# Moving the context split, the sigmoids and the key stores in a largest-output pass, and the row statistics of a masked attention

**Trace summary.** One profiled execution on the slowest core, in us unless ns is written; L12 is line 12 of the kernel. 1 busy time (PEld: TensorE's weight loads), 2 busy tenths in 40 slices (PEclk: granted clock), 3 DMA queues, 4 the chain that ended last, 5 costly groups with the idle time before them and its releaser, 6 DMA issues. The chain is left out here.

```text
span 3608.4 us, 51546 instructions
## 1 busy us (share of the span) xinstructions
PE 3250.0 (90%) x17336; PEld 2772.8 (77%) x17336; DVE 1960.4 (54%) x3277; ACT 1554.8 (43%) x2947; POOL 841.9 (23%) x1152
## 2 busy tenths in 40 slices
PE   7999979999999987998996886995968999999998
PEld 6989878888888875886885565884756777877776
DVE  3245467777777763555887996553863222222221
ACT  3222266666666652334776775553642111111110
POOL 0000066666666650000000440001730000000000
PEclk9999999999999998999998898997988999999999
DMA  6577654545455425554666676443642100111000
GB/s 182 146 242 229 206 166 145 149 137 150 135 146 152 135 82 198 185 188 150 225 217 218 193 244 214 164 167 112 219 140 79 50 21 21 36 35 36 30 24 12
DMA packets 362213, 503.42 MB, mean 140 GB/s; under 512 B 48835, under 2 KB 227379, under 8 KB 358081
## 3 DMA queue, kind: packets, MB, share of 16 engines
q1 hardware_dynamic: 359130, 491.16, 43.4%
q0 software_dynamic: 2864, 9.42, 0.7%
HBM read 292.83 MB, written 174.08 MB: 129 GB/s over the span
## 5 line engine op out<-in xcount | busy, mean ns | idle before, releaser
L2506 DVE SCALAR_TENSOR_TENSOR lf_hT<-lf_hb,lf_hT 128x512 fp32r<-128x512 f32 x128 | 88.6, 692 | 618.8 <-ACT lf_hT L2571 617.2
L2571 ACT ACTIVATE lf_hT<-lf_hb 128x512 fp32r<-128x512 f32 x128 | 76.6, 599 | 685.2 <-PE lf_py L188 636.3
L769 POOL TENSOR_TENSOR at_prob<-at_prob,at_rec 128x308 f32<-128x308 f32 (+1 forms) x256 | 261.7, 1045 | 264.0 <-DVE at_rec L811 263.4
L904 ACT ACTIVATE at_prob<-at_sc,at_nm 128x77 f32<-128x77 f32 (+1 forms) x1024 | 293.5, 383 | 41.4 <-DVE at_nm L798 41.4
L798 DVE TENSOR_REDUCE at_nm<-at_sc 128x4 f32<-128x308 f32 (+1 forms) x256 | 164.7, 685 | 171.4 <-PE at_sc L958 171.1
L917 ACT ACTIVATE at_pT<-at_tp 128x1024 fp32r<-128x1024 f32 x128 | 131.6, 1028 | 200.8 <-PE at_tp L968 200.8
L186 PE MATMUL lf_hb<-lf_xT,lf_w 128*128 128x512 f32 x512 | 204.9, 400 | 0.0
L188 PE MATMUL lf_hb<-lf_xT,lf_w 128*128 128x512 f32 x512 | 203.7, 398 | 0.0
L187 PE MATMUL lf_hb<-lf_xT,lf_w 128*128 128x512 f32 x512 | 203.2, 397 | 0.0
L188 PE MATMUL lf_py<-lf_w,lf_hT 128*128 128x512 f32 x512 | 202.6, 396 | 0.0
L186 PE MATMUL lf_py<-lf_w,lf_hT 128*128 128x512 f32 x512 | 202.5, 395 | 0.0
(11 more groups left out here) (323 smaller groups left out, 9648.4 us busy)
## 6 DMA issues: line engine op xcount, KB each, us to landing
at_kr<-k_rows SPq DMA_DIRECT2D x256, 128.0 KB, 2.8
at_qs<-at_qst SPq DMA_DIRECT2D x512, 64.0 KB, 2.0
raw_gate<-pg_stage SPq DMA_DIRECT2D x96, 256.0 KB, 2.0
pu_rg<-raw_gate SPq DMA_DIRECT2D x96, 256.0 KB
raw_up<-pu_stage SPq DMA_DIRECT2D x96, 256.0 KB, 2.1
om_raw<-raw_up SPq DMA_DIRECT2D x48, 512.0 KB, 4.1
dn_raw<-raw_up SPq DMA_DIRECT2D x48, 512.0 KB, 3.8
xn_parts<-pr_xturned SPq DMA_DIRECT2D x32, 512.0 KB, 4.9
```

Of the source, the lines that this page charges most:

```text
L769: ins = pool.tensor_tensor(prob[:, i, :, lo:hi], prob[:, i, :, lo:hi], rec[:, z, g, :].unsqueeze(2).broadcast_to([P, 2 * NTE, hi - lo]), A ...
L904: ins = act.activation(prob[:, i, m, lo:hi], sc[n % 2][:, m, lo:hi], ACT.Exp, bias=nm[:, n % 2, g, m:m + 1])
L2506: dve.scalar_tensor_tensor(hT[:, i, 1, :], hb[i][:], 0.0, hT[:, i, 0, :].bitcast(F32), ALU.max, ALU.subtract).then_inc(h_done, 1)
```

**Timings so far.**

| what | before |
|---|---|
| median of 3 runs | 3605.62 us (3603.48 to 3608.56) |
| the profiled execution, its span | 3610.11 us, 3608.4 us |
| busy, whole span | TensorE 90%, VectorE 54%, ScalarE 43%, GpSimd 23% |
| largest-output pass: first and last load of a tile of it | 1961.1 us, 2185.8 us |
| 2100 to 2130 us, in that pass: busy us of 30 | TensorE 26.52, VectorE 28.30, ScalarE 23.33, GpSimd 12.84; DMA engines 0.71, 228 GB/s |
| 1800 to 1830 us, in the up pass: busy us of 30 | TensorE 30.00, VectorE 26.70, ScalarE 20.11; DMA engines 0.71, 230 GB/s |
| 2580 to 2610 us, in masked attention: busy us of 30 | TensorE 30.00, VectorE 28.18, ScalarE 21.20, GpSimd 22.28; DMA engines 0.81, 260 GB/s |

**Task.**

```python
x = act_qdq(x)                                        # 16 bit, scale from the largest value
up = act_qdq(x @ lpbq_dequant(w_up).T)
gate = act_qdq(x @ lpbq_dequant(w_gate).T)
sig = fixed_qdq_u16(jax.nn.sigmoid(gate))
gate = act_qdq(gate * sig)
o = act_qdq(gate * up)                                # needs the largest |gate * up| of all tokens
return o @ lpbq_dequant(w_down).T
...
qp = _proj(q, W1, b1, W2, b2)                         # q = layernorm(x), k = v1 = context
kp = _proj(k, W1, b1, W2, b2)
qk = jnp.einsum('bqd,bkd->bqk', qp, kp) * scale + mask
return jnp.einsum('bqk,bkd->bqd', jax.nn.softmax(qk, axis=-1), v1)
```

**Change tried.** In the largest-output pass all sigmoids are loaded instead of every other one being computed, so the up pass stores all of them. ScalarE copies a turned context tile from PSUM straight into its high part, and VectorE subtracts that from PSUM for the low part; GpSimd had done both from a copy. The key and bias stores are issued by ScalarE and the context loads by GpSimd, both formerly by SP; the keys have four buffers instead of two. In the down projection GpSimd raises a one to the power -0.5. In masked attention GpSimd makes the shift of the layer norm, the biases of the keys are split in two rows and go through DRAM into a matmul over two rows of the split type, and the small loads for the last layer are issued by SP. The diff, cut to its core:

```diff
-                        if gate is not None and j % 4 > 1:
+                        if gate is not None:
                             wait_alone(sp, sq_done, KF * c + j + 3, spacer_s)
                             sp.dma_start(sq_d[bass.ds(c, 1), :, j * CT:(j + 1) * CT].rearrange("a p n -> p (a n)"), sq[:, j % 2, :]
...
-                    if j % 4 < 2:
-                        dve.wait_ge(sq_stored[j % 2], 16 * (KF // 4) * c + 16 * (j // 4) + 16)
+                    dve.wait_ge(sq_stored[j % 2], 16 * (KF // 2) * c + 16 * (j // 2) + 16)
...
-        sig = ph.sb("sig", [P, SC])
...
-        craw = ph.sb("craw", [P, KD, S])
-        rout = ph.sb("rout", [P, 2, CT])
+        rout = ph.sb("rout", [P, KD, CT])
...
-                    if n % 2:
-                        if n >= 2:
-                            sp.wait_ge(prod_done, n - 1)
-                        sp.dma_start(sq[:, 1, :], part(sq_d, n // SUB, n % SUB)).then_inc(sq_ready, 16)
-
-                def load_context(x):
...
-                        load_context(0)
...
-                    if n == 6:
-                        load_context(1)
-                    if context_due(n + 1):
-                        load_context(context_due(n + 1))
-                    if keys_due(n - 3):
-                        store_keys(*keys_due(n - 3))
-                    if bias_due(n - 3) is not None:
-                        store_bias(bias_due(n - 3))
...
-                def sigmoid(n):
-                    if n >= 2:
-                        act.wait_ge(sq_done, n // 2)
-                    act.activation(sig[:], place(n), ACT.Sigmoid, scale=scal[:, S_G:S_G + 1]).then_inc(sig_ready, 1)
...
                 def context(x):
+                    c, lo = x // 2, x % 2 * S
                     act.wait_ge(c_full, x + 1)
-                    if x:
-                        act.wait_ge(c_low, x)
-                    act.activation(craw[:], ctp[:], ACT.Copy).then_inc(c_out, 1)
+                    if c >= 2:
+                        act.wait_ge(t_full, c - 1)
+                    if c == 1:
+                        act.wait_ge(gc_full, 1)
+                    act.activation(cT[c % 2][:, 0, :, lo:lo + S], ctp[:], ACT.Copy).then_inc(c_hi, 1)
 
                 def keys(c, i):
                     act.wait_ge(r_full, KD * c + i + 1)
                     if c == 0 and i == 0:
                         act.wait_ge(gc_out, 2)
                         act.wait_ge(gb_low, 1)
-                    if KD * c + i >= 2:
-                        act.wait_ge(r_stored[i % 2], 16 * (2 * c + i // 2))
-                    act.activation(rout[:, i % 2, :], rb[i][:], ACT.Identity, bias=gcol[:, i:i + 1]).then_inc(r_out, 1)
+                    if c:
+                        act.wait_ge(r_stored[i], 16 * c)
+                    act.activation(rout[:, i, :], rb[i][:], ACT.Identity, bias=gcol[:, i:i + 1]).then_inc(r_out, 1)
 
...
+                def store_keys(c, i):
+                    wait_alone(act, r_out, KD * c + i + 1, spacer)
+                    act.dma_start(keys_d[NB * c:NB * (c + 1), :, i, :].rearrange("b p s -> p b s"), rout[:, i, :].rearrange("p (b s) -> p b s", b=NB)
+                                  ).then_inc(r_stored[i], 16)
+
+                def store_bias(c):
+                    wait_alone(act, t_out, c + 1, spacer)
+                    act.dma_start(bias_d[c:c + 1, :], trow[:, c % 2, :]).then_inc(t_stored[c % 2], 16)
+
                 for n in range(N):
                     products(n)
-                    if n % 2 and n + 3 < N:
-                        sigmoid(n + 3)
...
+                    if keys_due(n - 1):
+                        store_keys(*keys_due(n - 1))
+                    if bias_due(n - 1) is not None:
+                        store_bias(bias_due(n - 1))
...
-                def rounded(n):
-                    dve.wait_ge(sig_ready, n // 2 + 1)
-                    if n >= 2:
-                        dve.wait_ge(prod_done, n - 1)
-                    dve.tensor_scalar(sq[:, 0, :], sig[:], SIGQ, SIGQ - 1, ALU.mult, ALU.min).then_inc(sq_done, 1)
-
                 def products(n):
                     s = n % 2
-                    if s:
-                        dve.wait_ge(sq_ready, 16 * (n // 2) + 16)
-                    else:
-                        dve.wait_ge(sq_done, n // 2 + 1)
+                    dve.wait_ge(sq_ready[s], 16 * (n // 2) + 16)
                     if n >= 2:
                         dve.wait_ge(gate_ready, n - 1)
                     dve.tensor_tensor(prod[:, s, :], place(n), sq[:, s, :], ALU.mult).then_inc(prod_done, 1)
+
+                def context_low(x):
+                    c, lo = x // 2, x % 2 * S
+                    dve.wait_ge(c_hi, x + 1)
+                    dve.tensor_tensor(cT[c % 2][:, 1, :, lo:lo + S], ctp[:], cT[c % 2][:, 0, :, lo:lo + S].bitcast(F32), ALU.subtract).then_inc(c_low, 1)
 
...
-                rounded(0)
                 products(0)
                 products(1)
                 for n in range(N):
-                    if n % 2 == 0 and n + 2 < N:
-                        rounded(n + 2)
                     outputs(n)
                     if n + 2 < N:
                         products(n + 2)
+                    if n == 4:
+                        context_low(0)
+                    if n == 10:
+                        context_low(1)
+                    if context_due(n - 1):
+                        context_low(context_due(n - 1))
...
-                def context(x):
-                    c, lo = x // 2, x % 2 * S
-                    pool.wait_ge(c_out, x + 1)
-                    if c >= 2:
-                        pool.wait_ge(t_full, c - 1)
-                    if c == 1:
-                        pool.wait_ge(gc_full, 1)
-                    pool.tensor_copy(cT[c % 2][:, 0, :, lo:lo + S], craw[:]).then_inc(c_hi, 1)
-                    pool.wait_ge(c_hi, x + 1)
-                    pool.tensor_tensor(cT[c % 2][:, 1, :, lo:lo + S], craw[:], cT[c % 2][:, 0, :, lo:lo + S].bitcast(F32), ALU.subtract).then_inc(c_low, 1)
-
+                def load_context(x):
+                    if x:
+                        pool.wait_ge(c_full, x)
+                    pool.dma_start(cin[:], ctx_in[x * S:(x + 1) * S, :].rearrange("(t p) d -> p t d", p=P)).then_inc(c_ready, 16)
+
+                load_context(0)
                 pool.memset(betas, 1.0).then_inc(cleared, 1)
...
-                    context(x)
+                    load_context(x)
...
-                        pe.wait_ge(c_out, x)
+                        pe.wait_ge(c_low, x)
...
+                pool.memset(one[:], 1.0).then_inc(one_made, 1)
+                pool.wait_ge(one_made, 1)
+                pool.tensor_tensor(one[:], one[:], neghalf[:, 0:1], ALU.pow).then_inc(one_raised, 1)
...
-        trow = ph.sb("trow", [1, B, S])
-        ones = ph.sb("ones", [1, P])
+        traw = ph.sb("traw", [B, S])
+        tsplit = ph.sb("tsplit", [B, 2, S], F32R)
+        trow = ph.sb("trow", [2, B, S], F32R)
+        ones = ph.sb("ones", [2, P], F32R)
...
-            sp.dma_start(trow[:].rearrange("o b s -> o (b s)"), bias_d.rearrange("c n -> (c n)").rearrange("(o n) -> o n", o=1)).then_inc(m_ready, 16)
+            sp.dma_start(traw[:], bias_d.rearrange("c (b s) -> (c b) s", b=NB)).then_inc(traw_ready, 16)
             load_keys(1)
             load_values(1)
             load_x(2)
+            sp.wait_ge(t_low, 1)
+            sp.dma_start(split_d, tsplit[:].bitcast(F32)).then_inc(t_stored, 16)
             load_keys(2)
             load_x(3)
+            sp.wait_ge(t_stored, 16)
+            sp.dma_start(trow[:].bitcast(F32), split_d.rearrange("b a s -> a b s")).then_inc(t_ready, 16)
...
+                for i in (2 * s - 6, 2 * s - 5):
+                    if 0 <= i < sides.LOADS:
+                        sides.load(sp, i)
...
+                pool.wait_ge(rstd_ready, b + 1)
+                pool.tensor_tensor(shift[:, b % 2], minus[:, b % 2], rstd[:, b % 2], ALU.mult).then_inc(shift_ready, 1)
...
-                for i in range(2 * s - 2, 2 * s):
-                    if 0 <= i < sides.LOADS:
-                        sides.load(pool, i)
...
+                dve.tensor_scalar(minus[:, b % 2], mv[:, b % 2, :, 0], -1.0, None, ALU.mult)
                 dve.tensor_scalar(var[:], mv[:, b % 2, :, 1], EPS, None, ALU.add).then_inc(var_ready, 1)
-
-            def offset(b):
-                wait_alone(dve, rstd_ready, b + 1, spacer_d)
-                if b >= 2:
-                    dve.wait_ge(xn_ready, b - 1)
-                dve.scalar_tensor_tensor(shift[:, b % 2], mv[:, b % 2, :, 0], -1.0, rstd[:, b % 2], ALU.mult, ALU.mult).then_inc(shift_ready, 1)
...
+                if s == FIRST:
+                    dve.wait_ge(t_high, 1)
+                    dve.tensor_tensor(tsplit[:, 1, :], traw[:], tsplit[:, 0, :].bitcast(F32), ALU.subtract).then_inc(t_low, 1)
...
+                if s == FIRST + 1:
+                    act.wait_ge(traw_ready, 16)
```

(93 more changed lines are left out.)

**Effect.** New time over old: 0.9979, so close to no change.

The changed kernel takes 3600.41 us in the median of 13 runs (3594.5 to 3608.92), the kernel before 3608.56 us in 13 runs beside it (3603.07 to 3616.91): a ratio of 0.9979, 95% interval 0.9969 to 0.9989. Some 44 us were forecast; 8 us came.

What follows compares the result with a forecast made beforehand. VectorE was taken to bound the largest-output pass and TensorE masked attention's steady state. Gains of 28 us there, 11 us from the moved power and 5 us from bias products made 44 us off 3605.6: 3562 us, range 3544 to 3590.

Steps and rivals of the forecast that it cites:

- VectorE has 31.7 us less work in the pass, and 28 of it come off the time: Largest-output pass: faster products and no sigmoid rounding, less new low parts, take 31.7 us off VectorE; 28 us counted.
- TensorE, ScalarE and the DMA engines have little room behind it: Largest-output pass: TensorE, ScalarE with 40 new DMA issues and DMA engines with 6 MB more limit the gain to 28 us.
- The up pass can store twice as many sigmoids for nothing: Up pass: TensorE bounds it and DMA engines are at 0.71, so storing twice the sigmoids was counted as nothing.
- The first power in masked attention costs 11 us and can be moved: Head of masked attention: a power in the down projection moves GpSimd's first-use wait there, taking 11 us off the chain.
- Steady state of masked attention: TensorE bounds it, and the shorter bias products give some 5 us: Masked attention: TensorE is busy throughout; 64 bias passes of 0.478 us become 32 of one pass, some 5 us gained.
- The strongest way to a slower kernel: ScalarE's new DMA issues: Largest-output pass: in-order DMA issues cost 2 us in each of 32 key steps, 64 us, ending about 3654 us.

**Why the prediction was wrong.**

The main cause of the outcome is a closed ring of waits that the change made in the largest-output pass. It kept the pass from taking any of VectorE's saved time and made it 21.5 us longer, while masked attention gave back 30 us. The ring hangs on the low part of a context tile (a float32 tile is split in a high and a low part), which VectorE makes after the change and GpSimd made before. With nothing changed but its place in VectorE's order, ahead of the products instead of behind one, the kernel took 3564.4 us instead of 3600.4; with four sigmoid buffers loaded two steps sooner instead, 3561.9; with both, 3553.7; with the whole context path put back as it was before, 3563.4. The first two cut one ring at two places: 36 and 38.5 us alone, and 46.7 together instead of 74.5.

- **VectorE has 31.7 us less work in the pass, and 28 of it come off the time.** The first half held: its two products and the splits or roundings went from 168.2 to 140.5 us, 27.7 less. The second half, that this work comes off the time, is the step that failed. The prediction read "VectorE is busy 28.30 of 30 us" as a property of the pass; it was one of the order of waits before. There, TensorE could refill the PSUM tile of a turned context as soon as ScalarE had copied it. After the change the tile is free only when VectorE has made the low part, behind a product that waits for a sigmoid load, which SP issues only after ScalarE's next up copy, which stands behind ScalarE's wait for the next turned tile. One round took 12.82 us for two steps; with the low part ahead and the four buffers together two steps took 8.16. From its first load to the first matmul of the down projection the pass took 258.3 us before and 280.0 after; 237.6 with the low part ahead, 233.3 with the four buffers, 230.0 with both. The 28 us were there to be had, but only with the ring cut at both places (28.3).
- **TensorE, ScalarE and the DMA engines have little room behind it.** Counted at 4 us of loss, but not the trouble: with the low part ahead of the products the key steps (16 to 47, which make masked attention's keys) ran at 0.92 of the DMA engines and 311 GB/s, with the same transfers that moved at 0.71 and 234 GB/s in the ring.
- **The up pass can store twice as many sigmoids for nothing.** By the traces this held: the pass after it began 1.6 us later, and the gate pass ahead, in which no work was changed, had already begun 2.2 us later (its first tile out of PSUM at 1398.0 against 1395.8 us).
- **The first power in masked attention costs 11 us and can be moved.** It held: from 11.20 us between variance and power to 0.19, and the wait of 11.66 us now stands in the down projection where nothing hangs on it. The stretch to the first scores fell by 13.2 us; with the shift of the layer norm put back on VectorE it was still 10.2 us shorter than before. The prediction read the wait as a first use that has to be prepared; no run took that apart.
- **Steady state of masked attention: TensorE bounds it, and the shorter bias products give some 5 us.** From the first scores to the last output came 8.6 + 8.3 us, because the sum lacked a term: the shift, a 128x2 operation that took VectorE 2236 ns. With only that shift put back on VectorE the kernel lost some 14 us. The rest of the change then gave 7.3 us in that stretch, near the 5 forecast, and the moved shift the other 9.6. TensorE was full before, but VectorE stood right behind it: with the shift back VectorE waited for nobody and the period was 8.50 us, against 7.97 with the shift on GpSimd and 8.60 before.
- **The strongest way to a slower kernel: ScalarE's new DMA issues.** Not seen: an issue took 0.37 us on its queue, and with the low part ahead ScalarE issued them all in a pass 42 us shorter. The kernel did lose in this pass, but by the ring, which the prediction did not name.

With the ring cut at one place the kernels took 3564.4 and 3561.9 us, close to the 3562 of the forecast; that is partly chance, since by the traces masked attention gave 30 us instead of 16 and the pass 20.7 and 25.0 instead of 28.

Two rules of the Trainium skill bear on this. Perfetto Trace Analysis, section Optimization Strategy, says that the same gap repeating on the engine that should be saturated can mean too few buffers for the next tile. The trace agrees: VectorE waited 42.4 us for sigmoids while the keys were made, and with four buffers not at all. But with two buffers, too, the wait fell to 8.5 us once the low part stood ahead of the products. Perfetto Trace Analysis of the Trainium skill, section Identifying the Most-Contended Engine, would have the engine with the highest occupancy improved first. That is how the prediction went, and here the measurement decides otherwise: VectorE's work fell by 27.7 us and the pass got longer, until the ring was cut.

**What to carry to other kernels.**

When work moves from a side engine to the one that bounds a stage, write down what now has to happen before each buffer is free again, and follow it in program order through every engine until it closes; the sum along that ring is a lower bound of the period, whatever the busy times say. A small operation that frees a shared tile belongs at the head of its engine's step, not behind one that waits for a load; here that place alone was worth 36 us. After such a change read the waits first: when no engine is full in a stage, look for waits that point at each other.

**What the runs showed of the hardware.**

- A 128x2 operation of VectorE, the shift, took 2236 ns in the mean beside GpSimd's 128x1024 low parts of some 2.4 us each. In one sequence of the kernel before it ended when GpSimd's did, at 2595.91 and 2595.89 us:

```profile
2593.67 2.24 DVE L2061 SCALAR_TENSOR_TENSOR ma_shift<-ma_mv,ma_rstd 128x2 f32<-128x2 f32 x1
...
2593.51 2.38 POOL L2020 TENSOR_TENSOR ma_rT<-ma_rraw,ma_rT 128x1024 fp32r<-128x1024 f32 x1 [2.10 <-ACT ma_rT L2130]
```

  With the shift put back on VectorE in the changed kernel, the first one stood where GpSimd was idle (2530.22 to 2533.37 us) and took 141 ns; the median of the 16 was 2265. The 128x2 product that took its place on GpSimd took 197 ns. In the largest-output pass the gate product on VectorE fell from 1702 to 1287 ns in the mean when GpSimd no longer split tiles there, while low parts made by VectorE from PSUM took 1225 ns in masked attention, all within 2 ns of each other, with GpSimd busy 35.11 of 50 us from 2590 to 2640 us. The Trainium skill, GPSIMD Engine Reference, section Key points, says that GpSimd shares its SBUF interfaces with VectorE and that they contend where VectorE has two inputs in SBUF or uses a two-port mode. The trace agrees for the first case: the shift and the gate product read two operands from SBUF, the low parts read one of theirs from PSUM. It is not the only case here: the variance, which reads one operand from SBUF, took 630 ns in the median before, and in the same sequence it ended at 2598.28 us beside a GpSimd operation that ended at 2598.25; after the change, behind another small operation, it took 157 ns in the mean. Whether it used a two-port mode no run here shows.
- GpSimd's first power after its reduction over partitions came late wherever it stood: 11.20 us after its input in masked attention before the change, 11.66 us after the operation ahead of it in the down projection after, and 9.1 to 12.0 us there in the other runs that had it. The next powers had no such gap. What fills it, no run here took apart.
- TensorE's granted clock over the key steps was 0.88 in the ring, 0.92 before the change and 0.99 with the low part ahead. In the ring, eight transposes behind an idle gap of 5.30 us took 1.94 us at a granted clock of 0.50, the lower of its two levels (1.2 GHz); the eight of the round before, with matmuls right ahead of them, took 1.03 us at 1.00 (2.4 GHz). The low clock is a part of what the ring cost, and went with it.
